# A 16-head context attention step that takes its scores through SBUF, with linear, adapter and causal steps edited beside it

## What was changed

The context step gets `added`: a row block of zeros in SBUF, set by GpSimd. DVE then makes two passes of 154 columns for each item (bias minus score, with the maximum) where it made one reduction of 308, ACT reads the result from SBUF, and TensorE waits for DVE's maximum before it reuses a score bank. The next step's transposes move from round 1 to round 3, from bank O1 to a bank of the ring, and their copy on ACT to round 4; DVE's norm of the step before moves from ahead of the rounds into round 1. The causal step gets the same two moves, and an idle matmul (`idle`, which computes nothing that is used) at the head of the transposes of the first two rounds. In the linear step GpSimd's addition is dropped: DVE takes max(exp(min(x, 0)), x + 1) in one pass from the PSUM bank. In the adapter step the ReLU moves from ACT to DVE, as max(x, -b), the sum over both experts is taken before the product with `wo`, and that product has half as many matmuls. `turn_first` keeps its value of true in every step.

```diff
             def __init__(self, heads, dh, nkeys, added=None, causal=False, keys=None, queries=None,
-                         banks=None, split="ADDA", exes=None, late=None):
+                         banks=None, split="ADDA", exes=None, late=None, warm=(), turn_first=True):
                 self.heads, self.dh, self.nkeys, self.added, self.causal = heads, dh, nkeys, added, causal
...
                 self.x_done = None
+                self.warm = warm
+                self.turn_first = turn_first
                 self.late_at = {}
...
                             N = self.width(qts)
-                            pe.wait_ge(r.exped, 4 * rd + k + 1)
                             if s >= nb:
                                 self.evacuated(pe, r, s - nb)
+                            if rd in self.warm and k == 0:
+                                idle(pe, self.banks[s % nb])
+                            pe.wait_ge(r.exped, 4 * rd + k + 1)
                             ex = self.exes[(4 * rd + k) % len(self.exes)]
...
                         fill(act)
-                    turn_first = 1 <= i <= self.rounds
+                    turn_first = 1 <= i <= self.rounds and self.turn_first
                     for k in range(4):
...
                 self.qf, self.kf = QT[:, 0:4, :], QT[:, 4:8, :]
-                self.pos_part = wide[:, 0:4096].rearrange("p (c t) -> p c t", c=8)
                 self.vv = V[:, 0:NT * 144].rearrange("p (t h d) -> p t h d", t=NT, h=16)
...
                 self.pool_beside(pool)
-                for c in range(8):
-                    pool.wait_ge(r.hid_sb, c + 1)
-                    pool.wait_ge(r.hid_dve, 2 * c + 2)
-                    f = self.feature(c)
-                    pool.tensor_tensor(f, f, self.pos_part[:, c, :], ALU.add).then_inc(r.ready, 1)
...
                     if c >= 4:
-                        pe.wait_ge(r.hid_dve, 2 * (c - 4) + 2)
+                        pe.wait_ge(r.ready, c - 3)
                     if c < 4:
...
                     ins.then_inc(r.hid, 1)
-                for n in range(4, 8):
-                    pe.wait_ge(r.ready, n)
-                    idle(pe, S[0])
+                idle(pe, S[0])
                 pe.wait_ge(r.ready, 8)
...
                 for c in range(8):
-                    act.wait_ge(r.hid_dve, 2 * c + 2)
+                    act.wait_ge(r.hid_dve, c + 1)
                     f = self.feature(c)
...
                 self.beside(dve, 1)
-                for c in range(8):
-                    dve.wait_ge(r.hid, c + 1)
-                    dve.tensor_scalar(self.feature(c), RING[c % 4][:, :], 0.0, None, ALU.min).then_inc(r.hid_dve, 1)
-                    dve.tensor_scalar(self.pos_part[:, c, :], RING[c % 4][:, :], 0.0, None, ALU.max).then_inc(r.hid_dve, 1)
+                for c in range(9):
+                    if c < 8:
+                        dve.wait_ge(r.hid, c + 1)
+                        dve.tensor_scalar(self.feature(c), RING[c % 4][:, :], 0.0, None, ALU.min).then_inc(r.hid_dve, 1)
+                    if c >= 1:
+                        f = self.feature(c - 1)
+                        dve.wait_ge(r.hid_sb, c)
+                        dve.scalar_tensor_tensor(f, RING[(c - 1) % 4][:, :], 1.0, f, ALU.add, ALU.max).then_inc(r.ready, 1)
                 self.beside(dve, 2)
...
                 w, L = self.w, self.L
-                self.att = Attention(16, 8, CTX, keys=lambda c: KT[:, c, 0:CTX])
+                self.att = Attention(16, 8, CTX, keys=lambda c: KT[:, c, 0:CTX], late={3: ["X"]},
+                                     added=lambda h, qt: picked[:, 0, 0:CTX])
                 vrow = R_("L0x_bv", CK).rearrange("p (h d) -> p h d", h=16)
...
                 pool.memset(V[0:CK, 0:1024], 0.0).then_inc(self.r.ones, 1)
+                pool.memset(picked[:, 0, 0:CTX], 0.0).then_inc(self.r.ones, 1)
                 self.pool_beside(pool)
...
                 self.prev.took(pe)
-                self.att.pe(pe, r, ready=[(r.ready, 1)], wo=self.w("wo"), fill=self.nxt.pe_head,
-                            valued=[(self.nxt.r.xT, 1)])
+                self.att.x_done = self.nxt.r.xT
+                self.att.pe(pe, r, ready=[(r.ready, 1)], wo=self.w("wo"),
+                            late=lambda pe, j: self.nxt.pe_head(pe, self.att.late_bank(j)))
                 self.att.project(pe, r, self.w("wo"), 2, 3)
...
                 self.nxt.act_squares(act)
-                self.att.act(act, self.r, fill=self.nxt.act_head)
+                self.att.act(act, self.r, None, lambda act: self.nxt.act_head(act, self.att.late_bank("X")), 4)
...
                 self.beside(dve, 0, 1)
-                dve.wait_ge(r.ones, 1)
+                dve.wait_ge(r.ones, 2)
                 evacuate(dve, r, self.tab, "D")
...
                 dve.tensor_scalar(V[0:CK, 0:1024], V[0:CK, 0:1024], 0.0, None, ALU.max).then_inc(r.ready, 1)
-                self.beside(dve, 2, 3)
-                self.att.dve(dve, r)
+                self.att.dve(dve, r, None, lambda i: self.beside(dve, 2, 3) if i == 1 else None)
...
                 self.picked = [small[:, 640:672], small[:, 672:704]]
+                self.bias2, self.minus = small[:, 736:740], small[:, 740:744]
                 self.worth, self.twice = small[:, 620:624], small[:, 624:628]
...
                         if s:
-                            pe.wait_ge(r.hid_sb, c + 1)
+                            pe.wait_ge(r.hid_dve, c + 1)
                             pe.matmul(RING[c][:, :], w("wi")[:, c * P:(c + 1) * P], L.XT[:, :], start=True, stop=False)
...
                                   ).then_inc(r.hid, 1)
-                pe.wait_ge(r.hid_sb, 8)
+                pe.wait_ge(r.hid_dve, 8)
                 self.nxt.pe_head(pe)
...
                 for t in range(NT):
-                    for s in range(2):
-                        for c in range(4):
-                            ins = pe.matmul(OUT[:, t * P:(t + 1) * P], QT[:, 4 * s + c, t * P:(t + 1) * P],
-                                            w("wo")[:, c * P:(c + 1) * P], start=(s + c == 0), stop=(s + c == 4))
+                    for c in range(4):
+                        ins = pe.matmul(OUT[:, t * P:(t + 1) * P], QT[:, 4 + c, t * P:(t + 1) * P],
+                                        w("wo")[:, c * P:(c + 1) * P], start=(c == 0), stop=(c == 3))
                 ins.then_inc(r.out, 1)
...
                 act.activation(self.lowT[0], S[1][:, :], ACT.Copy).then_inc(r.attnT_sb, 1)
-                for n in range(8):
-                    act.wait_ge(r.hid, n + 1)
-                    act.activation(QT[:, n, :], RING[n % 4][:, :], ACT.Relu, bias=lora_bias[:, n % 4:n % 4 + 1]
-                                   ).then_inc(r.hid_sb, 1)
                 self.nxt.act_squares(act)
...
                     ch.inc(dve.tensor_scalar(self.picked[s], rank, float(s), None, ALU.is_equal))
+                ch.inc(dve.tensor_scalar(self.bias2, lora_bias[:, :], 2.0, None, ALU.mult))
+                ch.inc(dve.tensor_scalar(self.minus, lora_bias[:, :], -1.0, None, ALU.mult))
                 ch.join()
...
                 dve.tensor_copy(self.lowT[1], TB[:, :]).then_inc(r.mixed, 1)
-                self.beside(dve, 1, 2)
+                self.beside(dve, 1)
+                for n in range(8):
+                    c = n % 4
+                    dve.wait_ge(r.hid, n + 1)
+                    if n < 4:
+                        ins = dve.tensor_scalar(QT[:, c, :], RING[c][:, :], self.minus[:, c:c + 1], self.bias2[:, c:c + 1],
+                                                ALU.max, ALU.add)
+                    else:
+                        dve.wait_ge(r.hid_dve, c + 1)
+                        ins = dve.scalar_tensor_tensor(QT[:, n, :], RING[c][:, :], self.minus[:, c:c + 1], QT[:, c, :],
+                                                       ALU.max, ALU.add)
+                    ins.then_inc(r.hid_dve, 1)
+                self.beside(dve, 2)
                 ch.inc(dve.tensor_scalar(top, rank, 1.5, None, ALU.is_lt))
...
                 self.att = Attention(16, 8, SEQ, causal=True, keys=lambda c: KT[:, c, :],
-                                     added=lambda h, qt: relbias[:, h, SEQ - P * (qt + 1):SEQ])
+                                     added=lambda h, qt: relbias[:, h, SEQ - P * (qt + 1):SEQ], warm=(0, 1),
+                                     late={3: ["X"]})
                 rowsA = [([(w("wq")[:, c * P:(c + 1) * P], XT[:, :])], P, SEQ, "A", "act", QT[:, c, :],
...
                 self.prev.took(pe)
-                self.att.pe(pe, r, wo=self.w("wo"), fill=self.nxt.pe_head, valued=[(self.nxt.r.xT, 1)])
+                self.att.x_done = self.nxt.r.xT
+                self.att.pe(pe, r, wo=self.w("wo"), late=lambda pe, j: self.nxt.pe_head(pe, self.att.late_bank(j)))
                 self.att.project(pe, r, self.w("wo"), 2, 3)
...
                 self.nxt.act_squares(act)
-                self.att.act(act, self.r, fill=self.nxt.act_head)
```

(4 more changed lines are left out.)

## The program it belongs to

```python
# linear attention (16 heads, features of 32): the feature map is elu(x) + 1 = max(x, 0) + exp(min(x, 0)),
#   applied to q @ proj and k @ proj, before k^T v and q (k^T v)
# context attention (16 heads of 8, 154 context keys): q, k, v each relu(x @ W + b);
#   softmax(q k^T / sqrt(8)) @ v, no mask and no bias on the scores
def _L2_ffn_ref(...):                      # adapter (LoRA) experts, top 2 of 8
    logits = jnp.einsum('bsd,ed->bse', hidden_states, gate_w) + gate_b
    scores = jax.nn.softmax(logits, axis=-1)
    top_v, top_i = jax.lax.top_k(scores, TOP_K)
    val_sum = top_v.sum(axis=-1)           # one weight for both experts
    for e in range(E):
        count = (top_i == e).sum(axis=-1)
        gate = count * val_sum
        inter = x @ wi.T + bi + (x @ lora_A[e].T) @ lora_B[e].T
        expert_out = jax.nn.relu(inter) @ wo.T + bo
        out = out + gate[..., None] * expert_out
def _L3_attn_ref(...):                     # causal attention, 16 heads of 8, 512 keys
    scores = q @ k^T / sqrt(8) + rel_bias  # relative-position table
    scores = jnp.where(causal, scores, -inf)
    return softmax(scores) @ v @ WO.T + bO
```

## The kernel as it stood

| | |
|---|---|
| median of 3 runs | 4246.09 us |
| the profiled execution | 4237.18 us, span 4235.5 us, mean granted TensorE clock 0.978 |
| PE busy | 3931.4 us (93%) |
| DVE busy | 2733.0 us (65%) |
| ACT busy | 1994.9 us (47%) |
| POOL (GpSimd) busy | 988.0 us (23%) |

### Its profile

How to read it: one execution, slowest core, us unless ns; L and a number is a source line. 1 busy time by engine, 2 the same in 40 slices (tenths; PEclk the granted TensorE clock), 3 DMA queues, 4 the chain that set the end, 5 groups by cost and what they waited for, 6 DMA issues and landing times. The chain is left out here.

```text
span 4235.5 us, 70675 instructions
## 1 busy us (share of the span) xinstructions
PE 3931.4 (93%) x23644; PEld 2415.4 (57%) x23644; DVE 2733.0 (65%) x7612; ACT 1994.9 (47%) x5772; POOL 988.0 (23%) x1068
## 2 busy tenths in 40 slices
PE   7898899999999999999988998999999999999998
PEld 4645445565555655666646444456556556555665
DVE  4587767777777745764445877676777676456644
ACT  2632345655555534663226323455555555346632
POOL 2144323233222200000020453332333231100000
PEclk9899999999999999999988999999999999999999
DMA  2000000000000010010010000000000000201000
GB/s 88 10 17 1 4 20 17 23 17 23 17 24 2 25 57 21 20 48 9 7 55 5 17 1 17 7 17 23 17 23 17 23 2 25 74 4 44 24 9 11
DMA packets 15852, 91.88 MB, mean 22 GB/s; under 512 B 2176, under 2 KB 8064, under 8 KB 12032
## 3 DMA queue, kind: packets, MB, share of 16 engines
q1 hardware_dynamic: 15488, 87.27, 5.7%
HBM read 86.22 MB, written 1.05 MB: 21 GB/s over the span
## 5 line engine op out<-in xcount | busy, mean ns | idle before, releaser
L606 PE MATMUL ps_O<-wide,V 128*64 128x256 f32 (+4 forms) x5152 | 597.7, 394 | 1.9 <-ACT wide L634 1.8
L559 PE MATMUL ps_S<-KT,QT 64*128 64x154 f32 (+7 forms) x1936 | 382.5, 461 | 59.8 <-POOL QT L1617 25.3
L652 POOL COPY RX<-recips 128x256 f32<-128x256 f32 (+2 forms) x356 | 156.5, 440 | 1175.6 <-DVE recips L730 1170.3
L741 DVE TENSOR_TENSOR QT<-ps_O,RS 128x512 f32<-128x512 f32 x212 | 146.6, 692 | 400.1 <-PE ps_O L606 400.1
L687 ACT ACTIVATE EX<-NB,neg 128x154 f32<-128x154 f32 (+3 forms) x640 | 349.8, 551 | 103.8 <-DVE neg L715 103.8
L636 DVE COPY wide<-ps_P 128x512 f32<-128x512 f32 (+4 forms) x516 | 332.8, 647 | 85.9 <-PE ps_P L588 84.6
L606 PEld LDWEIGHTS ps_O<-wide,V 128*64 128x64 f32 (+4 forms) x5152 | 267.5, 128 | 195.8 <-issue 112.5
L429 POOL TENSOR_TENSOR small<-small 128x4 f32<-128x4 f32 x112 | 113.6, 1014 | 1043.7 <-DVE small L414 880.4
L559 PE MATMUL ps_T<-KT,QT 64*128 64x154 f32 (+5 forms) x968 | 323.2, 436 | 19.4 <-ACT EX L687 11.0
L559 PE MATMUL ps_OUT<-KT,QT 64*128 64x154 f32 (+5 forms) x968 | 334.1, 439 | 0.9 <-ACT EX L687 0.4
L634 ACT ACTIVATE wide<-ps_P 128x512 f32<-128x512 f32 (+4 forms) x456 | 255.3, 560 | 150.3 <-PE ps_P L588 150.3
(11 more groups left out here) (379 smaller groups left out, 8387.4 us busy)
## 6 DMA issues: line engine op xcount, KB each, us to landing
weights<-in_w_dram SPq DMA_DIRECT2D x10, 1664.0 KB, 6.8
weights<-in_w_dram SPq DMA_DIRECT2D x2, 6148.0 KB, 17.4
weights<-in_w5next_dram SPq DMA_DIRECT2D x6, 1664.0 KB, 6.9
weights<-in_w_dram SPq DMA_DIRECT2D x2, 4200.0 KB, 13.1
weights<-in_reltab_dram SPq DMA_DIRECT2D x2, 4096.0 KB, 13.7
weights<-in_w_dram SPq DMA_DIRECT2D x8, 640.0 KB, 3.9
weights<-in_w_dram SPq DMA_DIRECT2D x5, 832.0 KB, 4.4
weights<-in_w_dram SPq DMA_DIRECT2D x2, 2050.0 KB, 8.1
```

Of the source, the lines that this page charges most:

```text
L559: ins = pe.matmul(S4[k][:, a * N:(a + 1) * N], QT[strip, c, qts[a] * P:(qts[a] + 1) * P], self.keys(c)[strip, 0:N], start=True, stop=True)
L606: ins = pe.matmul(O1[self.slot * j:self.slot * (j + 1), q0 * P:(q0 + self.nq) * P], self.value(c * self.hpc + j, kc), self.probs(rd, j)[:, ...
L652: pool.tensor_copy(RX[:, q0 * P:(q0 + self.nq) * P].rearrange("p (n s) -> p n s", s=self.slot), of.unsqueeze(2).broadcast_to([P, self.nq * ...
L741: dve.tensor_tensor(self.out_chunk(c), O1[:, :], RS[:, c % 2, :], ALU.mult).then_inc(r.av_sb, 1)
```

## On the chip

New time over old: 0.9838, so faster.

The changed kernel takes 4175.77 us (median of 4 runs, 4172.13 to 4180.67) against 4243.74 us for the kernel before (4 runs), a ratio of 0.9838 with a 95% interval of 0.9819 to 0.9858. That is 68 us less, where 44 us were forecast; 4175.77 us is 26 us under the forecast 4202 us and 2 us under the lower end of its range, 4178 us.

A forecast was written before the change was run, and what follows sets the result against it. Where the change acts, a ring of waits, not one engine, was taken to bound the kernel. Savings of 22 + 6 + 12 + 8 = 48 us, less 4 us for overlap, gave 4202 us, range 4178 to 4228 us.

The forecast's parts named there:

- this mechanism: 16-head context rounds: a score bank is freed once DVE, not ACT, has read it; 22 us over 8 rounds and 4 steps.
- the 4 us taken off for overlap: Whole kernel: deduction of 4 us from the 48 us sum, for partial overlap with other waits.
- The failed step: 16-head context step: new round put at 5.0 us, 0.7 us less, judged beside L3Cross's 5.6 us; 22 us in all.
- The linear step: Linear step: without GpSimd's eight additions, DVE ends about 2 us sooner, four times; 8 us saved.
- The adapter step: Adapter step: halving the output product of 7.31 us on TensorE saves 14.6 us over four, 12 us net.
- the 2 us deducted for ReLUs queuing on DVE: Adapter step: 2 us off the 14.6 us saving, because the ReLU queues behind DVE's other work.
- The moves: Context and causal steps: norm taken from ahead of the rounds saves about 1 us a step, 8 us, less 2 us warming.
- The strongest rival: Context rounds: late DVE copies add 0.6 us to each of 32; adapter ReLUs cancel that saving; 4265 us; chance of slower 0.03.

## Looking back

### Why the prediction was right in its direction and 24 us short

**Main cause.** The kernel became faster, by 68 us (4243.74 to 4175.77 us), where 44 us were forecast, above all because in the 16-head context step TensorE may write the next round's scores as soon as DVE has taken the present ones to SBUF, and needn't wait for ACT's exponentials. With that one wait put back, and everything else of the change kept, the kernel took 4227.69 us, and with the whole context step as before 4218.79 us, against 4175.77 us. The prediction named this mechanism, and it is right. Its statement that every round of before began with DVE idle for 2.5 us holds only for every second round (the others had 0.7 to 1.5 us), but its 5.7 us a round is the mean of both kinds.

**How the 24 us come about.** Errors of both signs stand behind them. The context step gained 15.4 us more than forecast and the linear step 19.9 us less. Twenty attention steps that weren't named gained 8.4 us, everything else 4.7 us, and the 4 us taken off for overlap were not needed. Adapter and causal steps were off by 1.8 and 1.9 us in opposite directions. The other 11.5 us lie between the two profiled executions and the medians. That the time ended as near to the forecast as it did is in part luck: without the loss in the linear step the kernel took 4153.14 us, 49 us under the forecast.

**The failed step is the size of the context round.** The prediction put the new round at 5.0 us, from another step of 154 keys that takes 5.6 us a round, and so 22 us for 32 rounds, with 4 us for the norm taken out of the way. The trace has 4.45 us a round and 41.4 us for the four steps. The misstep was to take the round from a step that has its own waits (in its trace ACT waits 0.79 us for TensorE in each round, and copies reciprocals in each), and not from the engine that would bound this one. ACT was busy 4.2 us a round already, and the change takes no work from it: its eight exponentials now start 0.41 us apart, which is 3.3 us, its two copies take 0.48 us each, and the copy of reciprocals, 0.47 us in every second round, adds 0.24 us a round, 4.5 us by my sum. It is now busy for 18.00 of 18.00 us. With this work on ACT a round can't be shorter than that, and it is just that long.

**What the detour through SBUF costs ACT was not priced.** The prediction priced it on DVE alone, at 3.5 us a round; DVE is busy for 14.35 of 18 us, which is 3.5 us of a round of 4.45 us. ACT's exponentials of 154 columns, from a score bank before and from SBUF after (timelines of ACT):

```profile
154.53 0.38 ACT L687 ACTIVATE QT<-ps_S,neg 128x154 f32<-128x154 f32 x1
...
154.89 0.39 ACT L687 ACTIVATE QT<-ps_S,neg 128x154 f32<-128x154 f32 x1
```

```profile
154.16 0.44 ACT L691 ACTIVATE QT<-NB,neg 128x154 f32<-128x154 f32 x1
...
154.57 0.43 ACT L691 ACTIVATE QT<-NB,neg 128x154 f32<-128x154 f32 x1
```

They started 0.36 us apart and now start 0.41 us apart. In the trace of the kernel before, the later step of 154 keys, which reads its scores from SBUF, starts them 0.41 us apart as well. By the Trainium skill, in VectorE: DVE Perf Modes, section on the TRN2 errata, a ScalarE operation has a fixed part of 224 cycles from SBUF and 172 cycles from PSUM at 1.2 GHz; the difference would be 43 ns, as an estimate from that page, and the trace agrees with its 0.05 us. Eight of them make 0.4 us of a round that ACT bounds, so the release bought 1.3 us a round net of this.

**The linear step went the other way.** The prediction said that DVE, doing as many passes as before, would end 2 us ahead of GpSimd's additions, four times: 8 us gained. That part held: counted from the step's first projection of features, TensorE began the product with them 11.3 us later instead of 13.1 us. But the change also took out three of the four idle matmuls that fill TensorE's wait for the last features, and the prediction passed that over. TensorE then stood idle for 2.39 us, the granted clock behind it was 0.56 instead of 0.77 over the same 15 us, and 32 matmuls that had taken 3.87 us took 6.88 us. The four steps lost 11.9 us in this trace, and 4.5 to 5.1 us in the traces of four variants with the same code there; why this one lost more isn't known. With the four idle matmuls put back the kernel took 4153.14 us, and the four steps gained 13.4 us. The Trainium skill, in TensorE: Matmul & The Clock Gate, section on the HAM clock gate, has the array's clock set by how busy the engine has lately been; the two traces agree, 0.56 without and 0.89 with the idle matmuls.

**The adapter step was right, and sized closely.** Halving its output product was put at 12 us net; the product went from 7.31 to 3.74 us, which is 14.3 us in four steps, and the steps saved 13.8 us, and 12.1 to 13.4 us in the traces of five variants with the same code there. So the 2 us deducted for ReLUs queuing on DVE are there in some traces and hardly in others. No run had this step alone as before.

**The moves brought less in the context step.** Norm and transposes out of the start of the step were to give 1 us a step. In the context step they gave 0.5 us over four executions (the kernel without them took 4166.52 us, not slower at all, with overlapping intervals). That the norm costs in a round what it saved ahead of the rounds is likely, but was not shown. The causal steps, put at 2 us together, saved 0.1 us in the trace of the changed kernel and 2.6 to 2.8 us in four variants with the same code there; no run tells the moves and the idle matmuls in their first rounds apart. With the old order of two waits, told next, they were 0.3 us longer than before in one trace, so that order may be what gained here.

**One gain wasn't foreseen.** The diff swaps two waits ahead of the transposes in every attention step, so that TensorE waits for the free bank first and for the exponential second. The prediction did not mention it. It shortens 20 steps that the change doesn't otherwise touch by 0.4 us each, 8.4 us. With the order put back those 0.4 us are gone in the trace; the time, 4190.49 us, moved by about 11 us by the ratios, with overlapping intervals. Why the order matters at the level of the sequencer was not settled.

**The strongest rival was wrong.** It had DVE handing its copies over late, 0.6 us in each context round, and the time rising to 4265 us. In an 18 us stretch of the new rounds DVE is busy 14.35 us and ACT 18.00 us.

### What to carry to other kernels

When a wait between engines goes, size the new round by the busiest engine's own instruction spacing, not by a look-alike step with waits of its own; and charge that engine for reading from SBUF instead of PSUM. An engine off the path may read a bank early and copy it, if the copy is cheaper than the wait it frees: here 6.1 us a round with the wait against 4.45 us without. Don't take idle matmuls that fill a wait as free to remove: a gap of 2.4 us on TensorE, won by a faster neighbour, cost more in clock than the neighbour saved.

### What the runs showed of the hardware that was not expected

- ACT's exponentials of 154 columns start 0.41 us apart from SBUF and 0.36 us from PSUM.
- Behind a stretch with TensorE busy for 2.84 of 5.30 us the granted clock was 0.56 over 15 us (0.55 over 19 us); with idle matmuls in the gap it was 0.89 over the same 15 us. What the same code loses varies: 11.9 us over four linear steps in one trace, 4.5 to 5.1 us in four others.
- Two waits of TensorE in the other order changed 20 steps of 60 to 70 us by 0.4 us each (0.3 to 0.5 us), in five traces alike.
